# Factor splits two chunks ahead, last two tiles packed into a buffer of their own and used chunk by chunk, tower of pair 6 behind the last tile's products

**Trace summary.** The page is one execution under the profiler, slowest core; times in us unless marked ns, Lnnn a source line. Parts: engine busy times, 40 slices in busy tenths (PEclk is TensorE's granted clock), DMA queues, the critical chain, the costliest instruction groups (busy, mean ns, idle before and its releaser), DMA issues.

```text
span 416.9 us, 13994 instructions
## 1 busy us (share of the span) xinstructions
PE 351.0 (84%) x6208; PEld 319.4 (77%) x6208; DVE 202.9 (49%) x374; ACT 201.6 (48%) x348; POOL 262.9 (63%) x268
## 2 busy tenths in 40 slices
PE   0488999696999988998999998998999899659727
PEld 0487888596989977897979887897889798547526
DVE  1698987256445654554445734556355543111310
ACT  2338545734555555453473554555463366415312
POOL 5777777777777777777777777777777750000020
PEclk9999999989999999998999999999999999859959
DMA  7999533342234333342233323432434220000010
GB/s 201 234 230 307 177 98 105 97 108 77 65 93 108 105 75 100 102 111 65 78 107 88 112 69 96 109 103 68 107 97 114 66 63 6 18 3 2 21 21 1
DMA packets 23556, 39.63 MB, mean 95 GB/s; under 512 B 6374, under 2 KB 14562, under 8 KB 23496
## 3 DMA queue, kind: packets, MB, share of 16 engines
q0 software_dynamic: 8320, 16.82, 15.6%
q1 hardware_dynamic: 10772, 12.19, 11.8%
q10 hardware_dynamic: 4404, 9.74, 7.8%
HBM read 35.61 MB, written 0.01 MB: 85 GB/s over the span
## 4 chain that ended last, share of the span: by engine, by line
PE 71%; DVE 11%; DMA 6%; SPq 4%; ACT 4%; issue 2%; ACTq 1%; another core or an unknown queue 1%; DVEq 0%
PE bank_s L374 34%; PE bank_g L405 10%; PE bank_m L433 8%; PE bank_t L389 6%; PE bank_m L451 5%; DVE onehot L621 4%; SPq L274 4%; PE bank_m L413 3%; DMA products<-in_tbl 2%; DMA spread<-in_ids_select 2%; DVE products L632 2%; DVE packed_lo L640 2%; DVE lo L607 2%; ACT vecs L485 2%; PE bank_s L433 1%
## 5 line engine op out<-in xcount | busy, mean ns | idle before, releaser
L347 POOL DMA_INDIRECT gathered<-in_tbl,ids_all x256 | 259.7, 1014 | 79.8 <-issue 77.1
L374 PE MATMUL bank_s<-onehot,hi 125*128 125x256 f32 x656 | 174.1, 302 | 29.1 <-DVE onehot L621 29.0
L621 DVE TENSOR_SCALAR onehot<-spread,row 125x768 fp32r<-125x768 int32 (+1 forms) x272 | 143.6, 554 | 89.9 <-PE bank_s L374 80.5
L374 PE MATMUL bank_s<-onehot,lo 125*128 125x256 f32 x656 | 164.1, 286 | 0.0
L374 PEld LDWEIGHTS bank_s<-onehot,hi 125*128 125x128 f32 x656 | 127.5, 194 | 36.0 <-issue 18.2
L374 PEld LDWEIGHTS bank_s<-onehot,lo 125*128 125x128 f32 x656 | 127.9, 195 | 0.3
L485 ACT ACTIVATE vecs<-bank_t 128x512 f32<-128x512 f32 x64 | 77.9, 1218 | 42.5 <-PE bank_t L389 40.7
L632 DVE COPY products<-bank_g 26x416 f32<-26x416 f32 x64 | 37.7, 589 | 79.6 <-PE bank_g L405 76.6
L561 ACT ACTIVATE hidden<-bank_m,small 128x256 f32<-128x256 f32 x42 | 19.9, 475 | 85.2 <-PE bank_m L413 72.3
L405 PEld LDWEIGHTS bank_g<-vecs 128*26 128x26 f32 x4096 | 44.7, 104 | 15.4 <-issue 14.0
L405 PE MATMUL bank_g<-vecs 128*26 128x26 f32 x4096 | 53.7, 192 | 2.1 <-issue 1.4
(11 more groups left out here) (42 smaller groups left out, 168.5 us busy)
## 6 DMA issues: line engine op xcount, KB each, us to landing
spread<-in_ids_select ACTq DMA_DIRECT2D x22, 384.0 KB
gathered<-in_tbl,ids_all POOLq DMA_INDIRECT x256
products<-in_tbl SPq DMA_DIRECT2D x9, 448.0 KB
dense<-in_dense_t SPq DMA_DIRECT2D x8, 128.0 KB, 3.8
spread<-in_ids_select ACTq DMA_DIRECT2D x8, 128.0 KB
packed<-products SPq DMA_DIRECT2D x16, 64.0 KB
spread<-in_ids_select SPq DMA_DIRECT2D x2, 384.0 KB
products<-in_w_pairs SPq DMA_DIRECT2D x1, 768.0 KB, 5.1
```

The costliest lines, as they stand in the source:

```text
L347: pool.indirect_dma_start(out=gathered[:, t % 2, SLOT_OF_GROUP[g] + j, :], out_offset=None, in_=tables[f - 1][:, :], in_offset=bass.Indire ...
L374: last = nc.tensor.matmul(dst[:, at:at + COLS], part[0:SEL_P, c * D:(c + 1) * D], onehot[0:SEL_P, number % HOT_SLOTS, j * COLS:(j + 1) * C ...
L621: nc.vector.tensor_scalar(onehot[0:SEL_P, number % HOT_SLOTS, 0:n * COLS].rearrange("p (k b) -> p k b", k=n), ids_of(u, SEL_P), rows[0:SEL ...
```

**Timings so far.**

| What | us |
|---|---|
| Time before, median of 3 runs | 420.44 (419.95 to 421.02) |
| The profiled execution's own time | 418.72 |
| Its span | 416.9 |
| TensorE products busy | 351.0 (84% of the span) |
| VectorE busy | 202.9 (49%) |
| ScalarE busy | 201.6 (48%) |
| GpSimd busy (issuing gathers) | 262.9 (63%) |
| TensorE waiting for packed_lo before the tower products, pairs 0 to 6 | 17.3 |

**Task.**

```python
# ids [2048, 26]; tbl_f [1000 to 125000, 128]; r_dense_proj [2048, 128]
e = jnp.stack([tbl_f[ids[:, f]] for f in range(26)], axis=1)          # 26 embedding rows per sample
all_vecs = jnp.concatenate([r_dense_proj[:, None, :], e], axis=1)     # [2048, 27, 128]
interactions = jnp.einsum('bnd,bmd->bnm', all_vecs, all_vecs)
rows, cols = np.triu_indices(27, k=1)                                 # 351 pairs
z = jnp.concatenate([r_dense_proj, interactions[:, rows, cols]], axis=1)
h = jnp.concatenate([z, r_dense_proj], axis=1)                        # [2048, 607]
h = jnp.maximum(h @ W_top1 + b_top1, 0.0)                             # 512
h = jnp.maximum(h @ W_top2 + b_top2, 0.0)                             # 256
y = h @ W_top3                                                        # [2048, 1]
```

**Patch.**

- In the loop over the pairs the split of pair i-2 stands after the 14th chunk of the first two selections, not after the 16th (where the tower's first part stays).
- The first three one-hots ("lead") are built ahead of the splits of the first three tables, and the first products of each table of pair 0 wait for that table alone.
- Tiles 14 and 15 are packed into `packed_last`, a view of a vecs slot that is free by then, each by six DMAs of SyncE and six of GpSimd (before: tile 14 by SyncE alone, tile 15 by SyncE, ScalarE and GpSimd with four each). Each has a semaphore for each of the three chunks, and packing them doesn't wait for the split of pair 6.
- Nothing of pair 6's tower stands among the last clumps. Behind the products of tile 15 come the split of pair 6, its tower, and between its last parts the splits of pair 7, one chunk at a time. Pair 7's hidden1 goes chunk by chunk, its 4 parts in 4 banks.
- ids_of gives the same addresses as before (the condition taken out was true for all selections).

```diff
@@ -54,7 +54,8 @@
         _row += (_n1 - _n0) * (_m1 - _m0)
     CHUNK_SIZES.append(_row)
 NPAIRCHUNKS = len(CHUNK_SIZES)
-LAST_BY_SP, LAST_BY_ACT, LAST_BY_POOL = (0, 1, 4, 5), (2, 3, 10, 11), (6, 7, 8, 9)
+
+LAST_BY_SP, LAST_BY_POOL = (0, 1, 4, 5, 6, 7), (2, 3, 8, 9, 10, 11)
 PACK = 16 * len(PLACED)
 GRAM_ROWS = 16
 
...
@@ -104,12 +105,9 @@
     before, after = [], []
     i, second = divmod(t, 2)
     if t == TILES - 1:
-        before = {1: [("split", i - 1), ("hidden1", i - 1, 0), ("hidden1", i - 1, 1)],
-                  2: [("hidden1", i - 1, 2), ("hidden1", i - 1, 3)]}.get(g, [])
-        after = {0: [("hidden2", i - 2, 1), ("out", i - 2)], 2: [("hidden2", i - 1, 0)],
-                 3: [("hidden2", i - 1, 1), ("out", i - 1)]}.get(g, [])
+        after = {0: [("hidden2", i - 2, 1)], 1: [("out", i - 2)]}.get(g, [])
     elif second and i >= 1:
-        before = {3: [("split", i - 1), ("hidden1", i - 1, 0)]}.get(g, [])
+        before = {3: [("hidden1", i - 1, 0)]}.get(g, [])
     if second and 2 <= i < PAIRS - 1:
         after = {0: [("hidden2", i - 2, 1)], 1: [("out", i - 2)]}.get(g, [])
     if not second and i >= 2:
...
@@ -132,7 +130,7 @@
                 out += clumps.get(n, [])
         return out
 
-    out = [("table", k) for k in range(3)] + [("lead",)]
+    out = [("lead",)] + [("table", k) for k in range(3)]
     out += weave(chunks_of(0, 0) + chunks_of(1, 0),
                  {3: [("table", 3)], 7: [("table", 4)], 11: [("table", 5)], 16: [("table", 6)]})
     out += weave(chunks_of(0, 1) + chunks_of(1, 1),
...
@@ -143,14 +141,19 @@
     for g in range(NGROUPS):
         out += clump(2, g)
     for i in range(2, PAIRS):
-        out += weave(chunks_of(i, 0) + chunks_of(i, 1), {4 * g + 4: clump(2 * i - 1, g) for g in range(NGROUPS)})
+        clumps = {4 * g + 4: clump(2 * i - 1, g) for g in range(NGROUPS)}
+        clumps[14] = [("split", i - 2)]
+        out += weave(chunks_of(i, 0) + chunks_of(i, 1), clumps)
         out += weave(chunks_of(i, 2) + chunks_of(i, 3), {at: clump(2 * i, g) for g, at in enumerate((4, 8, 13, 17))})
     for g in range(NGROUPS):
         out += clump(TILES - 1, g)
-    out += [("dense", PAIRS - 1)] + [step for g in range(NGROUPS) for step in products_of(TILES - 1, g)]
-    out += [("split", PAIRS - 1)]
-    out += [("hidden1", PAIRS - 1, c) for c in range(HC1)] + [("hidden2", PAIRS - 1, c) for c in range(HC2)]
-    return out + [("out", PAIRS - 1)]
+    last = PAIRS - 1
+    out += [("dense", last)] + [step for g in range(NGROUPS) for step in products_of(TILES - 1, g)]
+    out += [("split", last - 1)] + [("hidden1", last - 1, c) for c in range(HC1)]
+    out += [("hidden2", last - 1, 0), ("last_split", 0)]
+    out += [("hidden2", last - 1, 1), ("last_split", 1), ("out", last - 1), ("last_hidden1", 0), ("last_split", 2)]
+    out += [("last_hidden1", 1), ("last_hidden1", 2)] + [("hidden2", last, c) for c in range(HC2)]
+    return out + [("out", last)]
 
 
 PLAN = plan()
...
@@ -213,6 +216,9 @@
         raw10 = hidden[:, :, :].rearrange("p c b -> p (c b)")[:, 0:10 * D]
         w1_raw = products_all[:, :, :].rearrange("p m b -> p (m b)")[:, 0:NPAIRCHUNKS * H1] \
             .rearrange("p (k n) -> p k n", n=H1)
+
+        packed_last = vecs[:, (TILES - 3) % VEC_SLOTS, :, :].rearrange("p b n -> p (b n)")[:, 0:NPAIRCHUNKS * COLS] \
+            .rearrange("p (k b) -> p k b", k=NPAIRCHUNKS)
         w1_tail = packed[:, 0:H1 // COLS, :].rearrange("p c b -> p (c b)")
 
         bank_s = [bank(f"bank_s{k}") for k in range(4)]
...
@@ -271,14 +278,15 @@
         def pack_part(engine, t, n):
             k, row, (n0, n1, m0, m1) = PLACED[n]
             s = t % 2
-            return engine.dma_start(packed[row:row + (n1 - n0) * (m1 - m0), k, s * P:(s + 1) * P],
+            to = packed if t < TILES - 2 else packed_last
+            return engine.dma_start(to[row:row + (n1 - n0) * (m1 - m0), k, s * P:(s + 1) * P],
                                     products(t)[n0:n1, m0 - 1:m1 - 1, :])
 
         def ids_of(u, partitions):
...
@@ -301,9 +309,13 @@
             def pack(t):
                 sp.wait_ge(s_g_act, 2 * t + 2)
                 sp.wait_ge(s_g_dve, 2 * t + 2)
+                if t >= TILES - 2:
+                    for n in LAST_BY_SP:
+                        pack_part(sp, t, n).then_inc(s_last[PLACED[n][0]], 16)
+                    return
                 if t >= 2 and t % 2 == 0:
                     sp.wait_ge(s_packed_lo, t // 2)
-                for n in range(len(PLACED)) if t < TILES - 1 else LAST_BY_SP:
+                for n in range(len(PLACED)):
                     pack_part(sp, t, n).then_inc(s_pack[t % 2], 16)
 
             sp.dma_start(ids_all[:, :, :], ids_gather).then_inc(s_ids, 16)
...
@@ -348,10 +360,11 @@
                             out=gathered[:, t % 2, SLOT_OF_GROUP[g] + j, :], out_offset=None, in_=tables[f - 1][:, :],
                             in_offset=bass.IndirectOffsetOnAxis(ap=ids_all[:, t, f - 1:f], axis=0)) \
                             .then_inc(s_gath[t % 2][g], 16)
-            pool.wait_ge(s_g_act, 2 * TILES)
-            pool.wait_ge(s_g_dve, 2 * TILES)
-            for n in LAST_BY_POOL:
-                pack_part(pool, TILES - 1, n).then_inc(s_pack_pool, 16)
+            for t in (TILES - 2, TILES - 1):
+                pool.wait_ge(s_g_act, 2 * t + 2)
+                pool.wait_ge(s_g_dve, 2 * t + 2)
+                for n in LAST_BY_POOL:
+                    pack_part(pool, t, n).then_inc(s_last_pool[PLACED[n][0]], 16)
 
         @block.tensor
         def _(pe):
...
@@ -362,13 +375,12 @@
                     if u >= 2:
 
                         pe.wait_ge(s_ev, evicted(u - 2, 1))
-                    if i == 0:
-                        pe.wait_ge(s_hi, STEP_AT[q] + len(features))
-                        pe.wait_ge(s_lo, STEP_AT[q] + len(features))
                 number = CHUNKS_BEFORE[u] + c
                 pe.wait_ge(s_onehot, number + 1)
                 for j in range(len(features)):
                     hi, lo, _, _ = table_of(STEP_AT[q] + j)
+                    if i == 0 and c == 0:
+                        pe.wait_ge(s_lo, STEP_AT[q] + j + 1)
                     dst, at = selected_bank(u, j)
                     for part in (hi, lo):
                         last = nc.tensor.matmul(dst[:, at:at + COLS], part[0:SEL_P, c * D:(c + 1) * D],
...
@@ -418,24 +430,33 @@
                 for c in range(HC1):
                     dense_part(unit, c)
 
+            def pair_products(dst, k, c, start, stop):
+                rows = CHUNK_SIZES[k]
+                for n, (w, x) in enumerate(((w1_hi, packed_hi), (w1_lo, packed_hi), (w1_hi, packed_lo))):
+                    last = nc.tensor.matmul(dst[:, 0:COLS], w[0:rows, k, c * P:(c + 1) * P], x[0:rows, k, :],
+                                            start=start and n == 0, stop=stop and n == 2)
+                return last
+
             def hidden1_part(unit, c):
                 use = use_of(unit, c)
-                dst = mlp_bank(use)[:, 0:COLS]
                 if c == 0:
                     if unit == 0:
                         pe.wait_ge(s_w1sum, 1)
                         pe.wait_ge(s_w1_lo, 1)
                     pe.wait_ge(s_packed_lo, unit + 1)
-                if 0 < use < LAST_USES:
+                if use > 0:
                     pe.wait_ge(s_m_act, use)
-                for k, rows in enumerate(CHUNK_SIZES):
-                    for n, (w, x) in enumerate(((w1_hi, packed_hi), (w1_lo, packed_hi), (w1_hi, packed_lo))):
-                        last = nc.tensor.matmul(dst, w[0:rows, k, c * P:(c + 1) * P], x[0:rows, k, :],
-                                                start=use < LAST_USES and k == 0 and n == 0,
-                                                stop=use >= LAST_USES and k == NPAIRCHUNKS - 1 and n == 2)
-                if use < LAST_USES:
-                    last = dense_part(unit, c)
-                last.then_inc(s_mlp, 1)
+                for k in range(NPAIRCHUNKS):
+                    pair_products(mlp_bank(use), k, c, k == 0, False)
+                dense_part(unit, c).then_inc(s_mlp, 1)
+
+            def last_hidden1(k):
+
+                pe.wait_ge(s_packed_lo, PAIRS + k)
+                for c in range(HC1):
+                    last = pair_products(mlp_bank(use_of(PAIRS - 1, c)), k, c, False, k == NPAIRCHUNKS - 1)
+                    if k == NPAIRCHUNKS - 1:
+                        last.then_inc(s_mlp, 1)
 
             def hidden2_part(unit, c):
                 use = use_of(unit, HC1 + c)
...
@@ -534,27 +557,24 @@
                                  .rearrange("p (r m) -> p m r", r=GRAM_ROWS))
                 last.then_inc(s_g_act, 1)
 
-            def pack_last():
-                t = TILES - 1
-                act.wait_ge(s_g_act, 2 * TILES)
-                act.wait_ge(s_g_dve, 2 * TILES)
-                for n in LAST_BY_ACT:
-                    pack_part(act, t, n).then_inc(s_pack_act, 16)
-
```

(39 more changed lines are left out.)

**Forecast.** The prediction took TensorE, busy for 84% of the span, to bound the kernel. Its terms for middle, end and start summed to 420.4 - 8 - 11 - 1 = 400.4 us; it predicted 400.5 us, range 396 to 407.

**After the run.** Faster: a run takes 4.5% less time than it did.

| Kernel | median us (lowest to highest) | ratio to the kernel before, 95% interval |
|---|---|---|
| before | 420.19 (417.61 to 421.02, 4 runs) | 1 |
| changed | 402.03 (398.2 to 404.85, 4 runs) | 0.955 [0.946, 0.963] |

The profiled execution of the changed kernel took 401.94 us, its span 400.1; the span before was 416.9. The measured median lies in the predicted range (400.5 us, 396 to 407). In every table and run here the median, lowest and highest are of all runs, while the ratio compares only the fast ones, those not over 1.5% above the fastest of the same kernel, so it can differ a little from the quotient of the medians.

The account below looks back on a forecast made before the run.

Parts of the forecast that it names:

- The waits of the steady pairs: Middle, first tower product of each pair: six TensorE waits of 1.7 us for packed_lo shrink to about 0.4, minus 8 us.
- The end: After the middle: standstills behind the last tiles' transfers shrink or go, and the last output comes about 11 us earlier.
- two standstills (6.90 and 10.13 us): End: the first goes, as nothing before the last products waits for pair 6; in the second pair 6's tower runs.
- a new wait of 3.5 us: End: TensorE newly waits for last copy, split of pair 6 and subtraction, some 3.5 us.
- The 36 last products: End: right behind other work they should need 4.3 us, instead of 5.96 with a slow start.
- The start: Start of the kernel: one-hots are built before the table splits finish, about minus 1 us.
- The feared loss by the earlier split: Strongest way to slower, about 423 us with the tower loss: selection starved about 2 us in six pairs; slower 0.02.
- The other half of that fear: End: tower of pair 6, wholly serial and at the lower clock, eats the end's gain; part of the 423 us case.

**Why the prediction was right.**

The change made the kernel 4.5% faster (420.19 to 402.03 us, ratio 0.955 [0.946, 0.963]). The main cause is waiting of TensorE that went away, in two places of nearly equal weight: 10.4 us of waiting before the steady pairs' towers became 2.2, and 17.0 us of standstill behind the last transfers became 5.4. Its busy time is the same (351.0 and 350.7 us). The profiled spans differ by 16.8 us: the middle (from the split of pair 0 to that of pair 5) gave 9.3, the end behind it 10.9, and the start took 3.4 back. Forecast were 8, 11 and 1 us of gain. Of these the first two held with their mechanism; the start was 4.4 us off in this execution, which the middle's surplus made up in part, and that part is luck.

- **The waits of the steady pairs: right.** It was forecast that six waits of 1.7 us for packed_lo shrink to 0.4 each, worth 8 us. They shrank from 1.72 to 0.35 us; over six pairs 10.4 us (17.3 less the 6.90 of pair 6) became 2.2 (5.5 less 3.31), which is 8.2. With this edit alone the kernel took 409.55 us against 421.88, ratio 0.980 [0.964, 0.996]. The five periods from pair 0's split to pair 5's took 218.5 to 220.9 us in the five executions that have the edit and 227.8 to 233.1 in the three that don't. Five waits are 6.9 us of the 9.3. Most of the rest is TensorE's busy time there, 212.1 us before and 210.2 after: in the kernel before the granted clock fell to 0.66 from 195 to 200 us, right behind the wait of pair 2, and in the changed one it was 1.00 in all five periods. The prediction did not have this part, and no run tested it by itself.
- **The end: right.** It was forecast that two standstills (6.90 and 10.13 us) go, that a new wait of 3.5 us comes, and that the last output comes 11 us earlier. The new wait is 3.31 us and the end stage 10.9 us shorter; with the end alone changed it was 9.3 us shorter, 77.3 us against 86.6. In the five executions with the new order it took 73.9 to 81.4 us, in the three without it 85.5 to 86.7. The terms that the prediction named (17.0 us of standstill and 1.7 of slow start gone, 3.5 new) add up to 15.2, and it did not say what takes the other 4 us. In the trace this is mostly a new standstill of 2.07 us, which it did not forecast, and three more waits of 0.56 us for a ReLU inside pair 6's tower.
- **What of the end makes the gain.** Pair 6's tower, moved behind the last products, stands where TensorE used to wait for the packing. The early packing isn't needed: when both last tiles were packed into the shared buffer and only after pair 6's split, packing began 9.9 us later and the end stage took 75.6 us, the same as with the buffer of their own (75.7). From the first product of pair 6's tower (370.25 us) to the first of pair 7's (388.54) 18 us pass, and the packing of both tiles by two queues takes about 10. What the second queue and the chunk by chunk work of pair 7 give by themselves was not tested. In the run with the shared buffer SyncE issued its half of the packing in 9.56 us, so both halves by SyncE alone would take about 19 (an estimate), more than the 18: there the second queue probably counts.
- **The 36 last products: right.** Forecast were 4.3 us instead of 5.96; they took 4.42. The slow start moved to pair 6's tower, where two parts took 2.29 us instead of 1.36. The Trainium skill ("TensorE: Matmul & The Clock Gate", Part 1) calls half rate the default state, released by activity; the traces agree, with 0.50 granted behind a standstill and 1.00 in the dense stretches. The same part says that the number of products at the lower rate differs between runs of one kernel. Here too: two of the four parts of pair 6's tower ran at it in one execution of the changed kernel and all four in another, and one to four in the five executions with the new order.
- **The start: the step that failed.** It was forecast that building the one-hots ahead of the table splits brings 1 us. In the profiled execution the split of pair 0 began 3.4 us later. TensorE did begin 5.2 us sooner (10.91 us, not 16.13), but it soon had to wait for one-hots that need a transfer of ids, and this was no sooner there (landed at 40.44 us, 40.03 before). So this transfer set the pace and not VectorE. The DMA engines were 96% to 100% busy from 20 to 40 us, which would explain it; no run tested that. TensorE's wait there grew from 1.31 to 2.99 us, and its clock fell (granted 0.65 from 42 to 46 us). That was not the rule either: a second execution of the changed kernel waited 1.90 us, kept its clock and was 2.7 us ahead of the kernel before. With the old start put back the changed kernel took 401.4 us, and 402.85 without that, each spread over about 7 us. So the part is worth nothing that these runs can measure, with either sign.
- **The feared loss by the earlier split did not come.** It was feared that it starves the selection. With the splits ahead alone TensorE's idle time before the selection's products was 28.7 us, against 29.1. The other half of that fear, pair 6's tower at the lower clock throughout, did come in one execution of the changed kernel: its end stage took 81.4 us, which left about half of the gain of the end.

**What to carry to other kernels.**

When a short chain of other engines (here a 1.05 us copy and a 1.09 us subtraction) feeds the bottleneck engine, place it by the engine's arrival: two chunks of 0.7 us ahead took 1.4 us off each wait, without moving any work. At the end of a kernel, look for finished input that can wait and run its work where the engine would stand behind transfers; when the transfers are then shorter than that work, an early buffer for them is worth nothing. An engine that starts sooner gains only if what it next waits for comes sooner too. Here that was a transfer among fully busy DMA engines: issued up to 2 us sooner, it landed between 1.3 us sooner and 3.3 us later.

**What the runs showed of the hardware.**

- A chain of dependent products with short gaps stayed at the lower clock nearly to its end. In one execution the tower of pair 6 ran at a granted 0.50 to 0.54 from 364 to 388 us with TensorE busy 82% to 86% of the time, and with gaps of 0.56 us for each ReLU; in another one of the same kernel the clock was back after two of the four parts. This is 5.7 us of difference in the end stage of one kernel (81.4 and 75.7 us), nearly as much as its first timed runs differ (398.2 to 404.85 us).
- A short standstill in dense work was sometimes followed by the lower clock. In the kernel before TensorE waited 1.7 to 1.8 us before each of six towers; behind two of these waits the granted clock fell (0.66 from 195 to 200 us, 0.64 from 331 to 334), and behind the other four it stayed at 1.00. Behind the six waits of 0.35 to 0.46 us in the changed kernel it stayed at 1.00 each time.
- TensorE stood still for 2.07 us after 213 of the last tile's 256 products, with nothing waited for; before the change the same 256 products ran through in 3.1 us. In the five executions with the new order the gap was 1.58 to 2.25 us, after 211 to 213 products. It was 2.18 us too when no packing was under way: in the kernel with the shared buffer the only packets from 361 to 368 us were two of the instruction queue, so contention with the packing isn't the reason. Supply of instructions would fit; no run tested it, and the cause stays open.
